# Four tiles of a fused attention and feed-forward kernel: transposed by DMA instead of TensorE, with casts and loads reordered around them

**Trace summary.** One profiled execution on the slowest core, in us unless ns is written; L12 is line 12 of the kernel. 1 busy time (PEld: TensorE's weight loads), 2 busy tenths in 40 slices (PEclk: granted clock), 3 DMA queues, 4 the chain that ended last, 5 costly groups with the idle time before them and its releaser, 6 DMA issues.

```text
span 1710.8 us, 27689 instructions; the slowest of 8 cores (1707.7 to 1710.8 us)
## 1 busy us (share of the span) xinstructions
PE 1689.7 (99%) x8555; PEld 786.8 (46%) x8555; DVE 990.0 (58%) x1838; ACT 658.0 (38%) x857; POOL 317.8 (19%) x950
## 2 busy tenths in 40 slices
PE   7999999999999999999999999999999999999998
PEld 3444444444444444444444444444444444444443
DVE  3767775555413455555565666676666665554555
ACT  3643333333313333433343434434443343433351
POOL 0421111111000111121112222222222212111112
PEclk9999999999999999999999999999999999999999
DMA  9888889895231344454455455677644444434332
GB/s 296 271 228 225 213 238 248 203 257 155 62 103 37 67 100 131 123 138 124 117 146 118 130 162 150 178 213 211 175 125 118 127 123 125 115 89 113 98 86 86
DMA packets 347378, 257.69 MB, mean 151 GB/s; under 512 B 271777, under 2 KB 304929, under 8 KB 343138
## 3 DMA queue, kind: packets, MB, share of 16 engines
q1 hardware_dynamic: 301298, 177.52, 42.5%
q10 hardware_dynamic: 45936, 78.40, 13.3%
HBM read 122.70 MB, written 67.11 MB: 111 GB/s over the span
## 4 chain that ended last, share of the span: by engine, by line
PE 97%; DVE 1%; DMA 1%; issue 0%; ACT 0%; POOL 0%; SPq 0%; ACTq 0%; DVEq 0%; POOLq 0%
PE S L554 27%; PE O L576 26%; PE F L608 12%; PE S L475 12%; PE F L511 6%; PE O L511 6%; PE F L612 2%; PE F L576 1%; PE F L497 1%; PE O L497 1%; PE X L588 1%; DMA wst<-wk 1%; PE S L358 1%; PE F L358 0%; PE O L358 0%
## 5 line engine op out<-in xcount | busy, mean ns | idle before, releaser
L554 PE MATMUL S<-hT,Gq 128*128 128x512 bf16 (+3 forms) x2240 | 452.8, 361 | 0.0
L576 PE MATMUL O<-V,PT 128*128 128x512 bf16 x2048 | 452.3, 379 | 0.1
L1048 ACT ACTIVATE SA<-S,cq 128x512 f32<-128x512 f32 (+3 forms) x288 | 186.3, 651 | 506.4 <-PE S L554 483.7
L554 PEld LDWEIGHTS S<-hT,Gq 128*128 128x128 bf16 x2240 | 215.1, 98 | 237.6
L576 PEld LDWEIGHTS O<-V,PT 128*128 128x128 bf16 x2048 | 200.2, 98 | 242.1 <-issue 1.3
L475 PE MATMUL S<-hT,M 128*128 128x512 bf16 x1024 | 231.1, 379 | 1.5 <-ACT Gst L1019 1.3
L608 PE MATMUL F<-W,h2T 128*128 128x512 bf16 x976 | 220.4, 379 | 0.2 <-DVE xr L886 0.2
L826 DVE TENSOR_REDUCE st<-SA 128x1 f32<-128x512 f32 (+3 forms) x288 | 175.0, 634 | 64.5 <-ACT SA L1048 57.3
L1057 ACT ACTIVATE P<-SA,st 128x1280 bf16<-128x1280 f32 (+13 forms) x104 | 142.4, 1369 | 68.9 <-DVE st L835 66.0
L475 PEld LDWEIGHTS S<-hT,M 128*128 128x128 bf16 x1024 | 99.8, 98 | 121.8 <-issue 2.7
L995 ACT ACTIVATE h<-xr,stA 128x1024 bf16<-128x1024 f32 x56 | 69.4, 1240 | 219.0 <-DVE junk L761 207.5
(11 more groups left out here) (144 smaller groups left out, 1359.1 us busy)
## 6 DMA issues: line engine op xcount, KB each, us to landing
xr<-x SPq DMA_DIRECT2D x124, 512.0 KB, 4.6
y<-xr ACTq DMA_DIRECT2D x63, 512.0 KB, 2.6
Gq<-g_scr SPq DMA_DIRECT2D x63, 256.0 KB, 3.0
g_scr<-Gst ACTq DMA_DIRECT2D x60, 256.0 KB, 3.3
h_scr<-hT SPq DMA_DIRECT2D x8, 1024.0 KB, 7.6
v_scr<-V ACTq DMA_DIRECT2D x8, 1024.0 KB, 8.3
hT<-h_scr ACTq DMA_DIRECT2D x8, 1024.0 KB, 5.1
V<-v_scr ACTq DMA_DIRECT2D x8, 1024.0 KB, 5.0
```

Of the source, the lines that this page charges most:

```text
L554: mm = t.matmul(out=SR[(j + 2) % 3][:, 0:wd], lhsT=gq(i)[:, dc * 128:(dc + 1) * 128], rhs=hT[:, sl * 4096 + dc * 512:sl * 4096 + dc * 512 ...
L576: mm = t.matmul(out=values_pair(i)[:, hh * 512:(hh + 1) * 512], lhsT=PT[:, (i % 2) * 4096 + blk * 128:(i % 2) * 4096 + (blk + 1) * 128], r ...
L1048: s.activation(out=SA[:, c * 512:c * 512 + wd], in_=SR[(j + 2) % 3][:, 0:wd], func=AF.Abs, bias=cq[:, seq * 32 + tile:seq * 32 + tile + 1] ...
```

**Old kernel.**

| | us |
|---|---|
| time, median of 3 runs | 1853.02 (1710.99 to 1862.4) |
| time of the profiled execution | 1712.32 |
| span of the profiled execution, slowest core | 1710.8 |
| TensorE busy | 1689.7 (99%) |
| VectorE busy | 990.0 (58%) |
| ScalarE busy | 658.0 (38%) |
| GpSimd busy | 317.8 (19%) |
| TensorE's share of the chain that ended last | 97% |

**Reference program.**

```python
# x: (16, 4096, 1024) float32; layernorm(x) = (x - mean) / sqrt(var + 1e-5)
h = layernorm(x)
q, k, v = h @ Wq.T + bq, h @ Wk.T + bk, h @ Wv.T + bv
s = q @ k.T / 32                       # per sequence
w = softmax(causal(abs(s)))            # scores times their sign
x = x + layernorm((w @ v) @ Wo.T + bo)
h2 = layernorm(x)
x = x + layernorm(h2 @ int4(kernel) + bias + (h2 @ a) @ b)
```

**Patch.** Tiles 4 to 7 get `T` steps, ahead of the first store of G, in place of their `PT` steps. The transpositions, their copies out of PSUM and their PSUM buffers fall away. Waits on these become waits on the DMA's semaphores, which count one more per tile from here on. Two casts of Wo go from ScalarE to VectorE, `J` 0 and 1 come later, the SyncE queue loads the slices 2 and 3 of Wv ahead of the transpositions (once `u_d` has counted 2), and the pairs 4, 5 and 6, 7 each stand ahead of one more store of G than before.

```diff
     for k in range(8):
         out.append(("WL", k, 0))
-        if k % 2:
-            out.append(("GS", k // 2))
-    out.append(("BO",))
+        if k == 3:
+            out += [("T", n) for n in range(4, 8)]
+        if k in (3, 5):
+            out.append(("GS", k // 2 - 1))
+    out += [("GS", 2), ("GS", 3), ("BO",)]
     out += [("X", n) for n in range(8, 12)]
-    out += [("WL", k, 1) for k in range(3)] + [("H", 4), ("H", 5), ("J", 0), ("J", 1)]
+    out += [("WL", k, 1) for k in range(3)] + [("H", 4), ("H", 5)]
     for c in range(8):
         out.append(("G", 0, c))
...
         elif c < 6:
-            out += [("PT", c + 2), ("C", c - 2, 1), ("C", c + 2, 1)]
-    out += [("J", n) for n in range(2, 8)]
+            out += [("C", c - 2, 1), ("C", c + 2, 1)]
+        if c == 3:
+            out.append(("J", 0))
+    out += [("J", n) for n in range(1, 8)]
...
-                if c == 0 and a < 2:
-                    tp_free(t, 4 * a + 2)
-                    tp_free(t, 4 * a + 3)
+                if c == 0 and a == 0:
+                    tp_free(t, 2)
+                    tp_free(t, 3)
                 elif c == 0:
                     for k in range(4):
-                        t.wait_ge(hx_tr[k], 16 * (a - 1))
+                        t.wait_ge(hx_tr[k], 16 * a)
...
-            elif kind == "C" and c == 0 and a % 2:
+            elif kind == "C" and a in ((1, 3) if c else (1, 3, 5, 7)):
                 merge_cast(v, a, c)
...
-            elif kind == "PT" and a % 2 == 0:
-                first_t_evac(s, a)
...
-            elif kind == "C" and c == 1 and a < 4:
+            elif kind == "C" and c == 1 and a in (0, 2):
...
             if j == 0:
                 sp.wait_ge(castq_d, 16)
+                if k == 2:
+                    sp.wait_ge(u_d, 2)
```

More of the change, by code:

```diff
@@ L253, in build_nc @@
         F = ps("F", 1024, F32)
-        TP = (T0, T1, T2, T3, T0, T2, T3, T0)
+        TP = (T0, T1, T2, T3)
         SR, PP = (S0, S1, S2), (O, F)
@@ L439, in first_t @@
                 t.wait_ge(m_eva, 6)
-            elif n < 4:
+            else:
                 t.wait_ge(m_eva, 8)
                 t.wait_ge(m_evv, 8)
-            else:
-                tp_free(t, (0, 2, 3, 4)[n - 4])
             for dc in range(8):
@@ L449, in tensor_a @@
         def tensor_a(t, kind, a=0, c=0):
-            if kind == "PT":
-                first_t(t, a)
-            elif kind == "S":
+            if kind == "S":
                 scores(t, a)
@@ L481, in tensor_a @@
                 pair_free(t, num)
-                tp_free(t, 5)
-                tp_free(t, 6)
+                tp_free(t, 2)
+                tp_free(t, 3)
                 t.wait_ge(casto_d, 8)
@@ L743, in vector_a @@
                 stats(v, a)
-            elif kind == "PT" and a % 2:
-                first_t_evac(v, a)
             elif kind == "S":
                 row_max(v, a, None)
-            elif kind == "C" and c == 0 and a % 2:
+            elif kind == "C" and a in ((1, 3) if c else (1, 3, 5, 7)):
                 merge_cast(v, a, c)
@@ L992, in ln1 @@
             if n >= 11:
-                s.wait_ge(hx_tr[(n - 3) % 4], 16 * ((n - 3) // 4 - 1))
+                s.wait_ge(hx_tr[(n - 3) % 4], 16 * ((n - 3) // 4))
                 s.wait_ge(c_d, JDONE[n - 3])
@@ L1170, in sync_a @@
                 if n == 20:
-                    sp.wait_ge(tp_d, 8)
+                    for k in range(4):
+                        sp.wait_ge(hx_tr[k], 16)
                     sp.wait_ge(c_d, max(JDONE[j] for j in range(4, 8)))
@@ L1177, in sync_a @@
                 dst = hT[:, g * 4096:(g + 1) * 4096].rearrange("p (dc j) -> p dc j", dc=8)[:, :, (n % 4) * 128:(n % 4 + 1) * 128]
-                if n >= 12:
-                    sp.wait_ge(hx_tr[n % 4], 16 * (n // 4 - 2))
+                if n >= 8:
+                    sp.wait_ge(hx_tr[n % 4], 16 * (n // 4 - 1))
                 sp.dma_start(out=dst, in_=hs(n), transpose=True).then_inc(hx_tr[n % 4], 16)
@@ L1191, in sync_a @@
                 g = AORD[a][1]
-                if a < 2:
-                    tp_free(sp, 4 * a + 2)
-                    tp_free(sp, 4 * a + 3)
+                if a == 0:
+                    tp_free(sp, 2)
+                    tp_free(sp, 3)
                 else:
                     for k in range(4):
-                        sp.wait_ge(hx_tr[k], 16 * (a - 1))
+                        sp.wait_ge(hx_tr[k], 16 * a)
                 sp.dma_start(out=h_scr[g], in_=hT[:, g * 4096:(g + 1) * 4096]).then_inc(hs_st[g], 16)
```

**After the run.** Slower: a run takes 0.76% more time than it did.

The changed kernel took 1724.64 us (median of 6 runs, 1723.64 to 1725.29), the kernel before 1713.16 us. The ratio is 1.0076, 95% interval 1.0066 to 1.0087: slower by about 13 us. The medians here count every run, and the ratios leave out the disturbed ones, such as the 1853 and 1862 us of the first table, without which the kernel before took 1711.69 us.

What follows compares the result with a forecast made beforehand. TensorE, 99% busy, was taken to bound the kernel. A ceiling of about 3.5 us, less about 0.8 for hT and banks emptied late, gave a gain of 2.7 us: from 1712.3 to 1709.5 us, range 1706 to 1714.

Steps and rivals of the forecast that it cites:

- what a late group 1 costs: After the opening: the time moves by as much as group 1's first product moves, unless something later catches it.
- the ceiling: Between the starts of groups 0 and 1 on TensorE: at most about 3.5 us gained from transpositions, waits and gaps.
- With 5.9 us from issue to landing hT is whole near 65: Tile 7's transposition before group 1: hT complete near 65 us, against 64.5 for TensorE without any wait.
- the 58.5 to 59.5 that were estimated: Tile 7's rows ready at 58.5 to 59.5 us, against 60.73 before, as VectorE disturbs GpSimd less.
- its strongest way to the other side: Transpositions share DMA queues with Wv and Wo loads: tile 7 at 71 us, group 1 some 3 us later, 1715 us.
- earlier loads of Wv as a help: Before N: loads of Wv go out earlier, casts should be done before N wants them, with some microseconds to spare.
- ScalarE's relief: Where ScalarE held TensorE up: two copies of 1.01 and two casts of 1.05 us taken away, 4.1 us.

**Why the prediction was wrong.**

The forecast was a gain of 2.7 us, to 1709.5 us, in a range of 1706 to 1714; measured were 1724.64 us, 0.76% slower.

**The main cause.** The four transpositions were issued into a stretch in which ScalarE's queue was loading Wo, so that tile 7 landed at 76.5 us and not near 65. TensorE had finished group 0 at 66.1 us and stood idle for 10.53 us. With the loads of Wo cut to a sixteenth, and nothing else altered, every transposition landed within 4.8 us on the slowest core and the kernel took 1710.21 us, a ratio of 0.9993 to the kernel before (0.9982 to 1.0004). With every byte loaded, but slices 3 to 7 of Wo behind the transpositions, no core waited longer than 1.1 us for one.

**Right: what bounds the kernel, and what a late group 1 costs.** Group 1's product began 8.58 us later and the work behind it 11.66 us later; the spans differ by 11.7 us. Nothing after the opening gave anything back.

**Right in kind, but never collected: the ceiling on TensorE's side.** Without the transpositions and with less work for ScalarE, group 0 took 15.22 us from its first product to its last, where 17.52 us had passed between the starts of the two groups. That is 2.3 us of the 3.5 that were called the ceiling. But even with the loads of Wo cut the kernel gained only about 1 us (the ratio of 0.9993, which may be no gain at all), and on its slowest core TensorE still waited 1.73 us for ScalarE to empty a bank. No run shows the 2.7 us.

**The step that failed: "With 5.9 us from issue to landing hT is whole near 65".** It put the wait for the issues of tiles 4 to 6 at nothing, and took the landing time from another stretch. Tile 7's rows were ready at 60.04 us, not far from the 58.5 to 59.5 that were estimated, and once issued it landed in 3.4 us. But it was issued at 73.1 us, because the issues of tiles 4, 5 and 6 held SyncE for 4.45, 11.53 and 3.74 us, and tiles 4 and 5 took 21.0 and 17.1 us to land.

The 5.9 us were read from transpositions of the same shape that came one at a time, some 3.5 us apart or more, later in the kernel before, on SyncE's queue with the loads of x. The DMA engines were about as full there; what differed is the queue. The queues of the kernel before from 50 to 80 us, into which the transpositions were moved, and from 98 to 140 us, where the 5.9 us were read (packets, MB, share of the 16 engines; q1 is SyncE's, q10 ScalarE's):

```profile
q1 hardware_dynamic: 2902, 4.23, 48.2%
q10 hardware_dynamic: 1675, 4.46, 43.6%
...
q1 hardware_dynamic: 12972, 11.25, 101.0%
q10 hardware_dynamic: 464, 0.24, 1.9%
```

In the changed kernel the transpositions met the loads on that second queue. From 61 to 65 us ScalarE's queue passed 290 packets with 1.06 MB and SyncE's 341 packets with 0.23 MB, in part still Wv. Over the whole run the change adds 4224 packets of under 512 bytes (276001 against 271777 on the profile's pages), about 1056 for each transposition, and a slice of Wo, at 1.06 MB in 290 packets, needs about 140 for its 0.5 MB. If the queues took turns packet by packet, one transposition would let some seven slices go by. That is an argument and not shown: the 341 against 290 packets agree with it, the 807 against 317 of the next 4 us less so, and the 465 against 46 from 69 to 73 us do not. The Trainium skill, page "DMA: Bandwidth & Descriptors", section "Queues, rings and completion order", says that each DMA engine does take such turns; whether its packets are those that the profile counts, no run here shows.

The rate of the transpositions by themselves was not the limit: from 74 us, with Wo done, tiles 4 to 7 landed 0.7 to 0.9 us apart. The Trainium skill, page "Advanced Engine Details and Errata", section "X-Bar Transpose (TRN2)", calls such transposes as fast as regular DMAs. This trace comes near that only for this stretch, where the DMA passed 270 to 294 GB/s (325 from 61 to 65 us, most of it loads), and not beside the loads, where tile 4 took 21.0 us.

**Foreseen, but far too small and too unlikely.** The forecast did name a collision with the loads of Wv and Wo as its strongest way to the other side, with tile 7 at 71 us and 1715 us. As to Wo it was the right mechanism; 76.5 us and 1724.64 us were the size. That ScalarE's queue took 43.6% of the DMA engines' time in the stretch of the move, and 1.9% where the 5.9 us were read, stood in the profile before, and was reason to make that the likeliest case.

**Left out: what stands behind the transpositions in the queue.** The issue of tile 5 alone held SyncE for 11.53 us, so the first store of G went out at 74.56 us, not at 57.58. Group 1 took 16.89 us where it had taken 13.81, and the granted clock stood at 0.50 from 75 to 80 us after the idle stretch. Of the 3.1 us more, 0.70 are a wait for ScalarE, and the other 2.4 or so are matmuls that ran slower. But keeping TensorE busy with matmuls that nobody reads, so that on the slowest core the clock stayed at 1.00, won nothing (1726.38 us): the late stores then held ScalarE there, and ScalarE TensorE, for 1.01 and 3.33 us. So of the 11.66 us some 8.6 are the late transpositions and some 3.1 the delay that follows, of which the clock and the late stores can each cause the better part.

**Wrong, without weight: earlier loads of Wv as a help.** The rest of the change, with tiles 4 to 7 still transposed by TensorE, gave a ratio of 1.0012 (1.0000 to 1.0024), not the gain that ScalarE's relief promised: the stores of G, now behind two more loads, landed later and made TensorE wait 1.70 and 3.13 us for ScalarE on the slowest core. And with Wv's slices 2 and 3 moved behind the transpositions these were as late (1727.90 us).

**What stays open.** That the loads of Wo made the transpositions late is shown; whether by their own queue or by their bytes, is not. With Wo's slices 3 to 7 in line on SyncE's queue, and every byte kept, the longest landing on the slowest core fell from 21.0 to 10.7 us and the time to 1719.16 us, which points to the second queue for a good part of the loss. With the same slices behind the transpositions tile 7 no longer kept TensorE waiting, but the casts of Wo and Wv did, and the kernel took 1720.39 us. How much of these two is sheer traffic and how much the order of their own queues and casts was not separated. Nor was it explained why from 69 to 73 us both queues together moved only 71 GB/s, with the engines' share above 1. ScalarE's queue had little left by then, 46 packets with 0.17 MB in these 4 us, and the transpositions crawled until the last of them was through, 465 packets in 4 us: over a third of the 10.53 us of idle time lies here.

**What to carry to other kernels.**

A transposition by DMA that lands in 3 to 7 us among loads of its own queue can take 20 beside a stream of loads on another; read which queues load in the stretch into which it is moved, not its landing time elsewhere, and not the DMA share alone, which was as high in both. Four transpositions of 0.45 us on a busy TensorE were cheaper here than the same four by DMA beside the loads of Wo. An issue that blocks holds everything behind it in its queue, so see also what stands there, and who waits for that.

**What the runs showed of the hardware.**

- A DMA transposition's issue took SyncE 1.23 to 1.99 us in the kernel before, where its own queue filled the DMA engines (101.0%) and ScalarE's took 1.9%. Beside the loads of Wo on ScalarE's queue one issue held SyncE for 11.53 us.
- Four transpositions of 256 KB, issued from 53.1 to 73.1 us, all landed between 74.1 and 76.5 us; once ScalarE's loads were through they passed at 270 to 294 GB/s.
- TensorE stopped at 66.1 us and began again at 76.64. Its granted clock was 1.00 from 65 to 70 us and 0.50, the lower of its two levels (1.2 GHz), from 75 to 80 us; the stretches show it falling and rising again (stretch and length in us, busy us of TensorE's matmuls, its weight loads, VectorE, ScalarE and GpSimd, granted clock, DMA share, GB/s):

```profile
70.00:75.00 5.00, 0.00 (x0) 0.00 (x0) 4.45 (x7) 0.00 (x0) 3.46 (x3) 0.59 1.27 124
75.00:80.00 5.00, 3.37 (x8) 1.17 (x9) 4.40 (x6) 0.00 (x0) 3.44 (x3) 0.50 1.00 225
80.00:85.00 5.00, 5.00 (x22) 2.21 (x21) 1.96 (x3) 1.38 (x2) 1.46 (x1) 0.88 0.94 290
```
